# Cross-attention and mixture-of-experts layer: the context of a batch prepared two steps ahead, with new orders of all engines and loads

## What was changed

The context gets a shift of its own: in step s its stages work on batch s+2, into the second of two pairs of `ctxT` tiles; the keys and values still belong to batch s+1. Before the first step the context of batch 1 is prepared beside all of batch 0 (`PREPARE`). All four engines have new orders. SyncE loads x and the context apart, and the context's load is the last of a step. The loop prepares one context more than there are batches (batch 31 is loaded again as number 32).

```diff
@@ class Attention:
     ORDER = {
-        "tensor": ("ctx0 o ctx1 S0 ctx2 xnT ctx3 logits v1 T0 S1 pos T1 v0 T2 k3 T3 S2 PV0 T4 k2 T5 k0 T6 oqT S3 T7 "
-                   "xqT wp T8 v2 T9 PV1 q T10 k1 T11 PV2 qT PV3").split(),
-        "vector": ("o_sums ctx0 o ctx1 M0 ctx2 ctx3 M1 logits LN r_sum r_probs r_top r_id r_expert ln_mv r_chosen "
-                   "r_mask o_top p_pick o_scale M2 p_slot M3 o_inv k3 x_norm M4 x_top p_valid p_row x_scale p_drop1 "
-                   "x_inv p_drop2 M5 k2 M6 k0 M7 wp x1 p_drop3 x1_stats p_int x1_mv h q xn p_next k1 qT").split(),
-        "scalar": ("ctx0 ctx1 ctx2 xnT ctx3 E0 logits E1 T0 T1 v1 E2 E3 v0 T2 k3 T3 T4 E4 k2 T5 E5 PV0 T6 oqT k0 T7 "
-                   "xqT E6 T8 E7 v2 T9 PV1 rms T10 k1 T11 PV2 qT PV3").split(),
-        "gpsimd": ("o o_int x_res ln_mv x_int x1_mv base q rms scatter").split(),
+        "tensor": ("S0 o v1 xnT T0 ctx0 S1 T1 logits T2 v0 T3 PV0 S2 oqT T4 k3 T5 k0 pos T6 ctx1 wp T7 ctx2 xqT S3 PV1 "
+                   "q T8 v2 T9 qT PV2 T10 k1 T11 k2 ctx3 PV3").split(),
+        "vector": ("M0 M1 o_sums o LN ln_mv M2 o_top o_scale logits o_inv M3 r_sum x_norm r_probs x_top ctx0 M4 r_top "
+                   "r_id r_expert M5 r_chosen r_mask x_scale x_inv k3 p_pick k0 ctx1 wp p_slot ctx2 M6 M7 p_valid q x1 "
+                   "x1_stats x1_mv p_row p_drop1 h p_drop2 p_drop3 qT p_int k1 xn k2 ctx3 p_next").split(),
+        "scalar": ("E0 E1 v1 T0 xnT ctx0 T1 E2 T2 logits E3 T3 v0 PV0 oqT T4 E4 k3 T5 E5 k0 T6 ctx1 T7 ctx2 xqT PV1 E6 "
+                   "T8 E7 v2 T9 T10 qT rms k1 PV2 T11 k2 ctx3 PV3").split(),
+        "gpsimd": ("o ln_mv x_res o_int x_int q x1_mv rms scatter base").split(),
     }
+    PREPARE = ("ctx0@0 ctx1@0 ctx2@0 ctx3@0 v1@0 v0@0 k3@0 k0@0 k1@0 xqT@0 v2@0 q@0 ctx0@1 ctx1@1 k2@0 ctx2@1 qT@0 "
+               "ctx3@1").split()
...
-    SHIFT = {"prep": 1, "attend": 0, "tail": -1, "route": -2}
+    SHIFT = {"ctx": 2, "prep": 1, "attend": 0, "tail": -1, "route": -2}
...
-    ctxT = [sb(f"ctxT{i}", [P, DC, MP], F32R) for i in range(2)]
+    ctxT = [None, [sb(f"ctxT1{i}", [P, DC, MP], F32R) for i in range(2)]]
...
+    sb = Zone(nc, c.after_common, MAP_TOP[1])
+    ctxT[0] = [sb(f"ctxT0{i}", [P, DC, MP], F32R) for i in range(2)]
...
         def load_ctx(b):
             settled(sp, prep_full, turn("ctx3", b - 1)[2])
-            sp.dma_start(ctx_in[:, :, :], ctx[b].rearrange("(m p) d -> p m d", p=KP)).then_inc(ctx_loaded, 16)
-
-        def load(b):
-            load_x(b)
-            load_ctx(b)
+            sp.dma_start(ctx_in[:, :, :], ctx[B - 1 if isinstance(b, int) and b == B else b].rearrange("(m p) d -> p m d", p=KP)).then_inc(ctx_loaded, 16)
...
+        load_ctx(1)
         for row, dst in ((bq, bq_row), (bp, bp_row), (w_norm, norm_row), (bkv[D:2 * D], bv_row)):
             sp.dma_start(dst[:, :], row.partition_broadcast(P)).then_inc(rows_loaded, 16)
...
-        load(1)
+        load_x(1)
...
-        load(2)
+        load_ctx(2)
+        load_x(2)
         store("xres", 0)
-        load(3)
+        load_ctx(3)
+        load_x(3)
         store("xres", 1)
         store("base", 0)
         store("xn", 0)
-        with sp.Fori(1, B - 3) as i:
-            load(i + 3)
-            for name, b in (("xres", i + 1), ("xnT", i - 1), ("rt", i - 1), ("base", i), ("xn", i)):
-                store(name, b)
...
+        load_ctx(4)
+        with sp.Fori(1, 28) as i:
+            store("xnT", i - 1)
+            load_x(i + 3)
+            store("xres", i + 1)
+            store("base", i)
+            store("xn", i)
+            store("rt", i - 1)
+            load_ctx(i + 4)
...
                 if name.startswith("ctx"):
-                    low(ctxT[1][:, i, 0:M], ps[:, 0:M], ctxT[0][:, i, 0:M], prep_done[bank])
+                    low(ctxT[k][1][:, i, 0:M], ps[:, 0:M], ctxT[k][0][:, i, 0:M], prep_done[bank])
...
-        for name in ("v0", "k3", "k2", "k0", "xqT"):
-            if name == "k3":
-                pe.wait_ge(wkv_lo, 2 * DC)
-            stage(name, 0, 0)
+        prepare(stage, "v0@0")
+        pe.wait_ge(wkv_lo, 2 * DC)
+        prepare(stage, "k3@0", "k0@0", "k1@0", "xqT@0")
...
-        for name in ("q", "k1", "qT"):
-            stage(name, 0, 0)
+        prepare(stage, "q@0", "ctx0@1", "ctx1@1", "k2@0", "ctx2@1", "qT@0", "ctx3@1")
```

More of the change, by code:

```diff
@@ L263 @@
     ORDER = {
-        "tensor": ("ctx0 o ctx1 S0 ctx2 xnT ctx3 logits v1 T0 S1 pos T1 v0 T2 k3 T3 S2 PV0 T4 k2 T5 k0 T6 oqT S3 T7 "
-                   "xqT wp T8 v2 T9 PV1 q T10 k1 T11 PV2 qT PV3").split(),
-        "vector": ("o_sums ctx0 o ctx1 M0 ctx2 ctx3 M1 logits LN r_sum r_probs r_top r_id r_expert ln_mv r_chosen "
-                   "r_mask o_top p_pick o_scale M2 p_slot M3 o_inv k3 x_norm M4 x_top p_valid p_row x_scale p_drop1 "
-                   "x_inv p_drop2 M5 k2 M6 k0 M7 wp x1 p_drop3 x1_stats p_int x1_mv h q xn p_next k1 qT").split(),
-        "scalar": ("ctx0 ctx1 ctx2 xnT ctx3 E0 logits E1 T0 T1 v1 E2 E3 v0 T2 k3 T3 T4 E4 k2 T5 E5 PV0 T6 oqT k0 T7 "
-                   "xqT E6 T8 E7 v2 T9 PV1 rms T10 k1 T11 PV2 qT PV3").split(),
-        "gpsimd": ("o o_int x_res ln_mv x_int x1_mv base q rms scatter").split(),
-    }
+        "tensor": ("S0 o v1 xnT T0 ctx0 S1 T1 logits T2 v0 T3 PV0 S2 oqT T4 k3 T5 k0 pos T6 ctx1 wp T7 ctx2 xqT S3 PV1 "
[6 more added lines that the diff above has]
+        "gpsimd": ("o ln_mv x_res o_int x_int q x1_mv rms scatter base").split(),
+    }
+    PREPARE = ("ctx0@0 ctx1@0 ctx2@0 ctx3@0 v1@0 v0@0 k3@0 k0@0 k1@0 xqT@0 v2@0 q@0 ctx0@1 ctx1@1 k2@0 ctx2@1 qT@0 "
+               "ctx3@1").split()
     FINAL = {
         "sync": ("hx hgate xnT@29 hgu1 hd1 hgu2 hd2 xres@31 w0 base@30 xn@30 rt@29 xnT@30 hgu3 base@31 hd3 xn@31 hgu4 "
-                 "rt@30 xnT@31 hd4 rt@31 hgu5 hd5 hbase slots0 w1 slots1 hstore").split(),
+                 "rt@30 xnT@31 hd4 rt@31 hgu5 hd5 hbase slots0 slots1 w1 hstore").split(),
         "tensor": ("S0@31 o@30 xnT@29 logits@29 S1@31 T0@31 T1@31 T2@31 S2@31 T3@31 PV0@31 T4@31 T5@31 S3@31 T6@31 "
@@ L413, in kind @@
     def kind(name):
-        return "prep" if name in PREP else "attend" if name in ATTEND else "route" if name in ROUTE else "tail"
+        return "ctx" if name[:3] == "ctx" else "prep" if name in PREP else "attend" if name in ATTEND else "route" if name in ROUTE else "tail"
     def steps(eng, order, stage, loop_entered=None, after_step0=None):
@@ L423, in step @@
                     stage(name, s + shift, (k + shift) % 2)
-        step(0, 0, ("prep", "attend"))
+        step(0, 0, ("ctx", "prep", "attend"))
         if after_step0:
             after_step0()
-        step(1, 1, ("prep", "attend", "tail"))
-        step(2, 0, ("prep", "attend", "tail", "route"))
+        step(1, 1, ("ctx", "prep", "attend", "tail"))
+        step(2, 0, ("ctx", "prep", "attend", "tail", "route"))
         with eng.Fori(0, (B - 4) // 2) as i:
@@ L432, in steps @@
             for k in range(2):
-                step(i * 2 + (3 + k), 1 - k, ("prep", "attend", "tail", "route"))
+                step(i * 2 + (3 + k), 1 - k, ("ctx", "prep", "attend", "tail", "route"))
         if loop_entered:
@@ L444, in final, with prepare, order_of @@
                 others(name)
+    TURNS_IN_ALL = len(Attention.PREPARE) + (B - 1) * NT
     def half_of(u):
         return slice((1 - u // DC) * D, (2 - u // DC) * D)
-    def turn(name, b):
-        u = TURNS.index(name)
-        return u % 2, b * (NT // 2) + u // 2, b * NT + (u + 1)
-    def split_count(name, b):
-        return b * NS + (SPLIT.index(name) + 1)
+    PREPARE = Attention.PREPARE
+    PREPARE_SPLIT = [t for t in PREPARE if t[0] == "k" or t[:3] == "ctx" or t[:2] == "qT"]
+    def prepare(stage, *entries):
+        for entry in entries:
+            name, _, b = entry.partition("@")
+            stage(name, int(b), int(b) % 2)
+    def turn(name, b):
+        if isinstance(b, int) and b < 0:
+            return 0, -1, 0
+        if isinstance(b, int) and f"{name}@{b}" in PREPARE:
+            u = PREPARE.index(f"{name}@{b}")
+            return u % 2, u // 2, u + 1
+        u, cycle = TURNS.index(name), b - 2 if name[:3] == "ctx" else b - 1
+        return u % 2, len(PREPARE) // 2 + cycle * (NT // 2) + u // 2, len(PREPARE) + cycle * NT + (u + 1)
+    def split_count(name, b):
+        if isinstance(b, int) and f"{name}@{b}" in PREPARE:
+            return PREPARE_SPLIT.index(f"{name}@{b}") + 1
+        cycle = b - 2 if name[:3] == "ctx" else b - 1
+        return len(PREPARE_SPLIT) + cycle * NS + (SPLIT.index(name) + 1)
+    def order_of(b):
+        return [t[:-2] for t in PREPARE if t[-2:] == "@0"] if isinstance(b, int) and b == 0 else TURNS
     def ctx_ready(eng, name, b):
-        if name == next(t for t in TURNS if t[0] in "kv"):
-            for t in [t for t in TURNS if t[:3] == "ctx"][-2:]:
+        if name == next(t for t in order_of(b) if t[0] in "kv"):
+            last = {}
+            for t in (f"ctx{i}" for i in range(DC)):
```

(86 more changed lines are left out.)

## What the kernel has to compute

```python
q = _qdq(x) @ _qdq(wq).T + bq               # x normalised; int8 steps per row
kv = cond @ wkv.T + bkv                     # cond: the batch's context, (375, 512)
k, v = jnp.split(kv, 2, axis=-1)
attn = softmax(einsum('bnhd,bmhd->bhnm', q, k) * scale)      # 16 heads of 32
o = einsum('bhnm,bmhd->bnhd', attn, v).reshape(B, N, C)
x = x + _qdq(o) @ _qdq(wp).T + bp
...
x = w_norm * rmsnorm(layernorm(x))          # then the router: logits, softmax, top 4 of 32
...
out = experts(x, sel, w_topk) + sigmoid(x @ w_shared_gate) * shared(x)
```

## Where the time went without the edit

| | |
|---|---|
| time, median of three runs | 2304.71 us (2296.25 to 2305.17) |
| the profiled execution's own time | 2297.92 us |
| its span | 2296.2 us |
| TensorE busy in the span | 97% |
| VectorE, ScalarE, GpSimd busy | 59%, 49%, 32% |
| stretch 160 to 1120 us (27 steps): TensorE busy in each 240 us | 236.48, 236.50, 236.99, 236.48 |
| stretch 50 to 80 us (first steps): TensorE busy, granted clock | 26.00 of 30 us, 0.77 |
| a value tile (12 matmuls) in the loop, at 462.23 us | 3.02 us |
| a value tile of step 1, at 103.34 us, after idle stretches of 3.12, 0.51 and 1.31 us | 5.45 us |

### Profiler output for the unedited kernel

How to read it: one execution, slowest core, us unless ns; L and a number is a source line. 1 busy time by engine, 2 the same in 40 slices (tenths; PEclk the granted TensorE clock), 3 DMA queues, 4 the chain that set the end, 5 groups by cost and what they waited for, 6 DMA issues and landing times.

```text
span 2296.2 us, 48199 instructions
## 1 busy us (share of the span) xinstructions
PE 2226.0 (97%) x16408; PEld 1888.1 (82%) x16408; DVE 1353.6 (59%) x2901; ACT 1126.0 (49%) x2684; POOL 742.1 (32%) x837
## 2 busy tenths in 40 slices
PE   6899999999999999999989999999998999999999
PEld 4788888888888888888867899999997888888887
DVE  4456666666666666665657476667666643443433
ACT  2566676666667666666664255555553110110100
POOL 1134434444444344444424133223322411211110
PEclk9899999999999999999979999999999999999999
DMA  4011211211212112112144577677767532322121
GB/s 128 23 58 46 63 51 50 67 47 53 61 44 62 51 50 67 48 53 63 38 122 122 167 246 244 224 236 249 242 222 240 167 105 73 92 73 92 55 73 37
DMA packets 167642, 241.35 MB, mean 105 GB/s; under 512 B 52416, under 2 KB 98496, under 8 KB 167584
## 3 DMA queue, kind: packets, MB, share of 16 engines
q1 hardware_dynamic: 149408, 194.36, 26.4%
q0 software_dynamic: 18176, 46.21, 6.9%
HBM read 193.11 MB, written 47.41 MB: 105 GB/s over the span
## 4 chain that ended last, share of the span: by engine, by line
PE 94%; DVE 2%; DMA 2%; ACT 1%; SPq 1%; issue 1%; POOL 0%; ACTq 0%; DVEq 0%; POOLq 0%
PE prep_ps L55 37%; PE s_ps L55 21%; PE pt_ps L1084 8%; PE pt_ps L55 8%; PE s_ps L1075 4%; PE tail_ps L1095 4%; PE tail_ps L55 2%; PE prep_ps L1034 2%; PE prep_ps L1059 1%; PE tail_ps L1122 1%; PE tail_ps L1112 1%; PE tail_ps L1101 1%; PE prep_ps L1064 1%; ACT xnT L975 1%; PE tail_ps L1350 1%
## 5 line engine op out<-in xcount | busy, mean ns | idle before, releaser
L55 PE MATMUL prep_ps<-wkvT,ctxT 128*125 128x512 f32 x1152 | 300.7, 411 | 4.2 <-DVE ctxT L668 3.8
L713 DVE TENSOR_REDUCE neg_max<-s_ps 112x2 f32<-112x750 f32 x256 | 237.7, 930 | 104.5 <-PE s_ps L1075 104.5
L55 PE MATMUL prep_ps<-ctxT,wkvT 128*128 128x376 f32 x1536 | 294.8, 341 | 1.3 <-DVE kT L698 1.3
L960 ACT ACTIVATE pT<-pt_ps 125x448 f32<-125x448 f32 x384 | 210.3, 548 | 163.2 <-PE pt_ps L1084 140.5
L953 ACT ACTIVATE probs<-s_ps,neg_max 112x375 f32<-112x375 f32 x512 | 289.3, 583 | 0.8 <-DVE neg_max L713 0.8
L55 PEld LDWEIGHTS prep_ps<-ctxT,wkvT 128*128 128x128 f32 x1536 | 258.7, 188 | 1.9 <-DVE kT L698 1.6
L55 PEld LDWEIGHTS prep_ps<-wkvT,ctxT 128*125 128x125 f32 x1152 | 212.2, 191 | 56.4 <-DVE ctxT L668 3.1
L1084 PEld LDWEIGHTS pt_ps<-ident,probs 112*125 112x125 f32 x1536 | 217.1, 192 | 43.3 <-issue 13.8
L1591 POOL DMA_INDIRECT picked<-expert_rows,rows x112 | 111.0, 991 | 433.6 <-DVE total L1703 360.1
L1084 PE MATMUL pt_ps<-ident,probs 112*125 112x112 f32 x1536 | 241.6, 280 | 4.8 <-ACT pT L960 4.6
L1335 POOL DMA_INDIRECT xg<-xn_rows,slots x64 | 126.9, 1983 | 304.1 <-DMA slots<-slot_tokens 274.0
(11 more groups left out here) (239 smaller groups left out, 4549.6 us busy)
## 6 DMA issues: line engine op xcount, KB each, us to landing
ctx_in<-in_ctx_dram SPq DMA_DIRECT2D x32, 750.0 KB
gate_in<-in_L_ffn_w_gate_dram SPq DMA_DIRECT2D x32, 704.0 KB, 4.7
up_in<-in_L_ffn_w_up_dram SPq DMA_DIRECT2D x32, 704.0 KB, 6.2
down_in<-in_L_ffn_w_down_dram SPq DMA_DIRECT2D x32, 512.0 KB, 7.1
expert_rows<-y SPq DMA_DIRECT2D x32, 512.0 KB, 2.7
x_in<-in_x_dram SPq DMA_DIRECT2D x32, 224.0 KB, 2.6
x_res<-in_x_dram SPq DMA_DIRECT2D x32, 224.0 KB, 2.7
base_rows<-base SPq DMA_DIRECT2D x32, 224.0 KB
```

What stands on the lines that cost most here:

```text
L55: done = nc.tensor.matmul(out, left[i], right[j], start=first and n == 0, stop=last and n == 2)
L713: dve.tensor_reduce(neg_max[:, 2 * p:2 * p + 2], s_ps[0:N, two, 0:M], axis=AX.X, op=ALU.max, negate=True).then_inc(max_ready, 1)
L960: act.activation(pT[u // KM % 2][:, u % KM, :], pt_ps[0:KP, 0:HG * N], ACT.Copy).then_inc(pt_done, 1)
```

## Measured

The kernel now needs 17.2% more time.

The changed kernel takes 2698.05 us (median of 4 runs, 2697.67 to 2699.31) against 2303.32 us before: a ratio of 1.172 (95% interval 1.170 to 1.175). The span of the profiled execution is 2696.4 us, 400.2 more than before. TensorE is busy in 86% of it, not 97%.

What follows compares the result with a forecast made beforehand. The prediction took TensorE to bound the attention loop, with the late context load stalling it. It summed 2305 + 300 (load wait) + 55 (clock) + 10 (early stalls) - 20 (gains) = 2650 us, between 2540 and 2740.

Steps and rivals of the forecast that it cites:

- The wait at the logits: TensorE's wait in the attention loop for xnT, 13.1 us in all; the new order removes it, about 14 us.
- The loop of qT, scatters, base, stores and load: Chain from ctx0 through ScalarE, GpSimd and SyncE to the context's landing: 46 us a round instead of 35.3.
- The wait for the load: TensorE's stall before ctx0 for the context's load: 10.7 us a step in 28 steps from step 3, 300 us.
- The single tile: ctx_in, reloadable only after ctx3: 8.4 us load against about 6 us of matmuls, at least 2.5 us stall every step.
- the low clock: Idle stretches on TensorE lower its clock (a value tile 5.45 us instead of 3.02): 2 us a step, 55 us.
- The net step: Loop step: 10.7 us longer by the load's wait, 2 us by the clock, less the gain at the logits.
- The start: First steps: 10 us of early stalls, 2 us for another batch of context transposes, some 8 us of stalls spared.

## Afterwards

### Why the prediction was right, and where it missed

The main cause of the measured outcome is the place of the context's load. `ctx_in` is one tile, ctx3 now reads it at the end of the step, and the load that refills it stands in SyncE's queue behind the store of base, which GpSimd now adds after four scatters. TensorE waits 10.3 to 11.2 us for that load in each of 28 steps, where the loop before had no such wait, and its clock falls to 0.50 in the idle stretch. With ctx3 in the middle of the step, the load early in the queue, and all else of the change kept, the kernel took 2306.4 us: 392 of the 395 us of loss were gone.

The prediction was 2650 us; measured were 2698.

- The wait at the logits goes from the loop: right. It was 13.1 us in 27 steps before and does not occur in the loop after.
- The loop of qT, scatters, base, stores and load was forecast at 28.5 us for the first scatter, 35 for base, 37.5 for the issue and 46 for the landing, counted from ctx0. Measured: 29.8, 35.9, 38.4 and 48.4. The order of the links was right and every link came a little late: the clock stretches the work at the head of the step (from ctx0 to qT 25.1 us, and 21.9 in a step with filler matmuls whose clock stayed at 1.00), and the load took 10.0 us from its issue instead of 8.4, with the stores moving beside it.
- The wait for the load was forecast at 10.7 us in 28 steps and is 10.7 on average (299.4 us in 28). Part of that is luck: the load landed 2.4 us later than forecast, but TensorE's own work in the round was longer as well (37.7 us in the round read from the trace, against the 35.3 of a step that the sum took off), and the two cancel in the wait.
- The single tile, freed only by ctx3, was by itself put at a stall of at least 2.5 us a step. With the load put ahead of the stores alone the wait was 4.7 us a step and the kernel took 2524.43 us; with base put ahead of the scatters alone it took 2567.35. So the queue is somewhat over half of the wait, and the tile the rest.
- The forecast priced the low clock at 2 us a step: mis-sized. TensorE needs 3.45 us longer for the work of a step after (38.24 against 34.79). With filler matmuls in place of most of the wait, one and the same run took 48.20 us a step while the clock fell and 44.68 while it stayed at 1.00.
- The net step was thus forecast 12.2 us longer (10.7 and 2, less 0.5 for the logits), 342 us over the 28 steps. These run from the softmax sums of batch 2 to those of batch 30 (189.25 to 1556.46 us after, 175.66 to 1163.90 before) and came out 13.5 longer each, 379 us in all.
- The start was forecast 4 us longer (10 of early stalls and 2 for one more batch of transposes, less 8 that the context of batch 1, prepared ahead, was to spare): wrong. The sums of batch 2 come 13.6 us later than before. Up to 115 us TensorE waits 32.1 us in all against 28.3, since new waits took the place of the old ones, among them 2.80 us for the first keys and 3.96 us for the first softmax of step 1; and another 4.32 us, for the context's load, come in the step after.
- The end was left out: 7.6 us from the sums of batch 30 on. The last step waits 14.26 us at the logits instead of 4.20, because ScalarE there stands 14.04 us instead of 5.09 for weights whose load SyncE issues behind the same late stores.

The Trainium skill, page "DMA: Bandwidth & Descriptors", section "Why a DMA increments its semaphore by 16 and not by 1", says that a transfer is spread over the largest number of engines up to 16 that divides the slowest dimension on both of its sides. By that rule the 125 partitions of `ctx_in` give 5 engines, an estimated share of 0.31 of the 16. The trace agrees: while the context alone moves, at 124 GB/s, the DMA share is 0.33.

### What to carry to other kernels

Preparing something earlier does not help if the raw data still lands in one buffer: find the last reader of that buffer, add the load's measured length, and compare with the time to its first use in the next round. In a queue served in order a load is as late as the latest store ahead of it, so follow that store back to the engine that makes its data: here putting one addition back ahead of four scatters gained 131 of the 395 us. An idle stretch of a fast engine can cost a second time in its clock, here 3.5 us a step beside a wait of 10.7, so price both.

### What the runs showed that was not expected

TensorE stood for 7.09 us without a releaser at the head of every second step once 36 matmuls a step had been added to its two-step loop, and instruction loads rose from 37 packets (0.61 MB) to 155 (2.54 MB); with ten plain float32 matmuls a step, each of which the trace shows as two, 47 packets and no such stand. Between 400 and 1480 us, inside the loop, 97 packets came with the 36 matmuls, and none with the ten or without any. So a loop longer by 144 instructions (36 matmuls with their weight loads, in two steps) had to load some anew in each round, and one longer by 80 did not. The Trainium skill, page "Runtime: NRT & Kernel Launch", section "Instruction fetch mechanics", says that a taken branch whose target lies outside the window of instructions at hand must fetch it before execution goes on. The run agrees: the stand comes at the head of the loop, 7.09 us long, and only with the added packets, two of which came during it.

The clock did not answer to the idle stretch in one way. With ten plain float32 matmuls filling 8.8 us of each wait, it fell behind waits of 1.74 to 2.48 us in 22 steps and stayed at 1.00 behind waits of 1.55 to 1.92 us in the next five, in one run; with 36 matmuls in the three-pass format filling 8.4 us, it stayed at 1.00 behind 3 waits of 14, all 14 of them 2.15 to 2.59 us long. So neither the format nor the length of the gap alone decides it, and what does stays open.
